# A mixture-of-experts block that runs each expert on its own 160 token slots instead of on all 1024 tokens

**Trace summary.** One profiled execution on the slowest core, in us unless ns is written; L12 is line 12 of the kernel. 1 busy time (PEld: TensorE's weight loads), 2 busy tenths in 40 slices (PEclk: granted clock), 3 DMA queues, 4 the chain that ended last, 5 costly groups with the idle time before them and its releaser, 6 DMA issues.

```text
span 1107.8 us, 8435 instructions
## 1 busy us (share of the span) xinstructions
PE 946.9 (85%) x2648; PEld 398.8 (36%) x2648; DVE 750.0 (68%) x922; ACT 597.3 (54%) x954; POOL 396.0 (36%) x175
## 2 busy tenths in 40 slices
PE   6697678998999868788897978889898878899997
PEld 2233223444443323333332323333333334644443
DVE  0899955435221279999999999998999884442222
ACT  3776341013444557667585767757576553434444
POOL 1456442000000036575657566575556560000000
PEclk9799879999999989999999999999899899989999
DMA  6001000400000000100000000100000021000000
GB/s 222 0 1 37 1 1 11 160 9 1 0 1 1 0 0 1 37 10 0 10 11 36 1 0 10 38 10 0 10 1 1 0 103 50 1 1 0 1 1 20
DMA packets 5565, 22.11 MB, mean 20 GB/s; under 512 B 1136, under 2 KB 1264, under 8 KB 4656
## 3 DMA queue, kind: packets, MB, share of 16 engines
q1 hardware_dynamic: 5520, 21.57, 5.4%
HBM read 21.05 MB, written 0.52 MB: 19 GB/s over the span
## 4 chain that ended last, share of the span: by engine, by line
PE 51%; DVE 24%; issue 12%; ACT 12%; POOL 0%; DMA 0%; SPq 0%; DVEq 0%; ACTq 0%
DVE arena L1064 11%; PE bank L605 10%; PE bank L629 9%; DVE bank L1057 7%; PE bank L381 6%; PE bank L425 6%; PE bank L570 3%; PE bank L565 2%; ACT ffw L815 2%; PE bank L408 2%; PE bank L692 1%; ACT ffw L809 1%; PE bank L412 1%; PE bank L387 1%; ACT L793 1%
## 5 line engine op out<-in xcount | busy, mean ns | idle before, releaser
L1064 DVE TENSOR_TENSOR_SCAN arena<-ffw,bank 128x512 f32<-128x512 f32 x320 | 371.8, 1203 | 1.1 <-ACT ffw L809 0.5
L1343 POOL TENSOR_TENSOR arena<-arena,ffw 128x1024 f32<-128x1024 f32 x80 | 188.5, 2357 | 154.3 <-DVE arena L1064 117.6
L1343 POOL TENSOR_TENSOR KE_mid<-arena,ffw 128x1024 f32<-128x1024 f32 x80 | 188.6, 2358 | 142.1 <-DVE arena L1064 132.6
L1057 DVE TENSOR_TENSOR bank<-arena,bank 128x512 f32<-128x512 f32 x320 | 203.4, 681 | 21.6 <-PE bank L408 21.2
L815 ACT ACTIVATE ffw<-bank 128x512 f32<-128x512 f32 x160 | 95.0, 594 | 216.1 <-PE bank L412 215.9
L809 ACT ACTIVATE ffw<-arena,negA 128x504 f32<-128x504 f32 x320 | 208.2, 706 | 0.3
L425 PE MATMUL bank<-KE_mid,const 128*128 128x512 f32 x320 | 155.0, 613 | 4.2 <-POOL KE_mid L1343 4.2
L425 PE MATMUL bank<-arena,const 128*128 128x512 f32 x320 | 154.1, 613 | 0.0
L629 PE MATMUL bank<-arena,ffw 128*128 128x512 f32 x256 | 132.1, 598 | 3.7 <-ACT arena L942 3.6
L605 PE MATMUL bank<-X,ffw 128*128 128x512 f32 x256 | 133.2, 603 | 0.0
L408 PE MATMUL bank<-parts,bc_sel 96*128 96x512 bf16 x160 | 63.9, 399 | 76.8 <-DVE bank L1057 76.8
(11 more groups left out here) (153 smaller groups left out, 947.8 us busy)
## 6 DMA issues: line engine op xcount, KB each, us to landing
ffw<-in_w SPq DMA_DIRECT2D x4, 2048.0 KB, 11.7
wconv<-in_conv_w SPq DMA_DIRECT2D x5, 512.0 KB, 4.7
late<-in_late SPq DMA_DIRECT2D x10, 256.0 KB, 2.6
early<-in_early SPq DMA_DIRECT2D x5, 499.0 KB, 3.8
pio<-in_pin SPq DMA_DIRECT2D x1, 1024.0 KB, 11.6
pio<-in_pout SPq DMA_DIRECT2D x1, 1024.0 KB, 13.8
bc_sel<-in_bc_sel SPq DMA_DIRECT2D x1, 768.0 KB, 9.2
X<-in_x SPq DMA_DIRECT2D x1, 512.0 KB, 4.0
```

What stands on the lines that cost most here:

```text
L1057: V.tensor_tensor(DBU[:, c], DU[h][:, c], BB, ALU.mult).then_inc(dbu_ready, 1)
L1064: V.tensor_tensor_scan(H[n % H_RING][:, c], DA[:, n % DA_RING, c], DBU[:, c], 0.0, ALU.mult, ALU.add).then_inc(scan_done, 1)
L1343: G_.tensor_tensor(G[n % G_RING], H[n % H_RING], CS[n % CS_RING].unsqueeze(1).broadcast_to([P, CH, HALF]), ALU.mult).then_inc(g_ready, 1)
```

**Starting point.**

| what | us |
|---|---|
| median of 3 runs | 1114.8 (1109.93 to 1117.86) |
| the profiled execution, its own time | 1109.56 |
| its span in the trace | 1107.8 |
| TensorE matmul busy | 946.9 (85% of the span) |
| VectorE busy | 750.0 (68%) |
| ScalarE busy | 597.3 (54%) |
| GpSimd busy | 396.0 (36%) |
| chain of waits: TensorE, VectorE, ScalarE | 51%, 24%, 12% of the span |

**Reference program.**

```python
T, E, F, CAP = 1024, 8, 512, 160
probs = softmax(tokens @ gate_w)
mask1 = one_hot(argmax(probs), E)                       # [T, E]
pos = cumsum(mask1, axis=0) - 1
sec_mask = mask1[:, :, None] * one_hot(pos, CAP)        # [T, E, CAP]
combine_weights = probs[:, :, None] * sec_mask
expert_input = einsum('tec,td->ecd', sec_mask, tokens)
h = relu(einsum('ecd,edf->ecf', expert_input, w1))
expert_output = einsum('ecf,efd->ecd', h, w2)
out = einsum('tec,ecd->td', combine_weights, expert_output)
```

**Modification.** The first expert block no longer runs all experts on all tokens. A router finds each token's expert and, by a product with a triangular matrix of ones, its place in that expert's queue. VectorE builds one-hot masks of 128 tokens x 1280 slots, and TensorE multiplies the transposed tokens by them, which gathers the tokens into 8 x 160 slots (`dispatch`). Each expert then runs on its 160 columns. The second product is taken with the hidden columns as weights, so that outputs lie as slots x features, and ten tiles of such outputs are multiplied by one-hot masks of 128 slots x 512 tokens (`combine`) to bring them back to tokens. The probability of each token's expert multiplies the result. `norm_and_prepare` comes behind the block as a whole. The second expert block keeps its form.

```diff
+MO_STEPS = ["max", "shift", "sum", "recip", "prob", "top", "below", "key", "index", "mask", "placed", "place", "over", "base", "slot",
+            "tail", "past", "main", "moved", "packed"]
+SLOTS = NE * CAP
+SLOT_COLS = [(0, 512), (512, 1024), (1024, SLOTS)]
+TAIL = CAP - P
+TILES = [0, 1, 2, 3, 8, 4, 5, 6, 7, 9]
+M_RING = 3
...
# sync
+                if k == 0:
+                    sp.dma_start(iota, ins["iota"].unsqueeze(0).broadcast_to([P, SLOTS])).then_inc(ld_iota, 16)
...
# tensor
+                def positions():
+
+                    pe.wait_ge(mo_vec, mo_step("mask"))
+                    pos = bank[:, 6, PAIRS * NE:2 * PAIRS * NE]
+                    mm(pos, tri, mo_m, start=True, stop=False)
+                    for j in range(PAIRS - 1):
...
+                def dispatch(j):
+
+                    pe.wait_ge(mo_mask, j + 1)
+                    pe.wait_ge(mo_xte, j // 4 + 1)
+                    for b, (lo, hi) in enumerate(SLOT_COLS):
+                        last = mm(bank[:, b, 0:hi - lo], XT[:, j * P:(j + 1) * P], MASK[j % M_RING][:, lo:hi],
+                                  start=(j == 0), stop=(j == PAIRS - 1))
+                    last.then_inc(mo_disp, 1)
+
+                def spread_tokens(col, banks):
                     for j in range(PAIRS):
+                        last = mm(bank[:, banks[j // 4], j % 4 * P:(j % 4 + 1) * P], col[:, j:j + 1].broadcast_to([P, P]), ident,
+                                  start=True, stop=True)
...
+                def first_product(u):
+                    e, hp = divmod(u, 2)
...
+                    if u >= 2:
+                        pe.wait_ge(mo_act, u - 1)
+                    for c in range(2):
+                        f = 2 * hp + c
+                        last = mm(bank[:, 3 + u % 2, c * CAP:(c + 1) * CAP], w1[:, e, f * P:(f + 1) * P], XD[:, e * CAP:(e + 1) * CAP],
+                                  start=True, stop=True)
+                    last.then_inc(mo_h, 1)
+
+                def second_product(u):
+
+                    e, hp = divmod(u, 2)
+                    pe.wait_ge(mo_act, u + 1)
+                    q = e % 4
+                    for c in range(2):
+                        f = 2 * hp + c
+                        h = HE[u % 2][:, c * CAP:(c + 1) * CAP]
+                        mm(bank[:, 5 + e // 4, q * P:(q + 1) * P], h[:, 0:P], w2[:, e, f], start=(f == 0), stop=(f == FC - 1))
+                        last = mm(bank[q * TAIL:(q + 1) * TAIL, TAIL_BANK[e // 4], 0:P], h[:, P:CAP], w2[:, e, f],
+                                  start=(f == 0), stop=(f == FC - 1))
+                    last.then_inc(mo_w2, 1)
+
+                def combine(h):
+                    for i, k in enumerate(TILES):
...
+                        last = mm(bank[:, h], EO[:, k], half(PUT[k], h), start=(i == 0), stop=(i == len(TILES) - 1))
+                    last.then_inc(mo_out, 1)
...
+                turn(0)
+                ln_centre(1, 1, R, (xa_res, 2))
+                logits(0)
+                ln_variance(1, 1, bank[:, 2])
+                pe.wait_ge(ln_out, 4)
+                logits(1)
+                turn(1)
+                positions()
+                for j in range(PAIRS):
+                    dispatch(j)
+                    if j == 3:
+                        pe.wait_ge(mo_vec, mo_step("packed"))
+                        spread_tokens(mo_packed, (5, 6))
+                    if j == 4:
+                        spread_tokens(mo_top, (7, 3))
+                pe.wait_ge(mo_bce, 4)
+                pe.wait_ge(ld_ff0, 32)
+                for u in range(2 * NE + 1):
+                    if u < 2 * NE:
+                        first_product(u)
+                    if u:
+                        second_product(u - 1)
+                for h in range(2):
+                    combine(h)
+
+            def norm_and_prepare():
+                ln_centre(2, 0, R, (mo_sum, 1))
+                ln_variance(2, 0, bank[:, 0])
+                ln_centre(2, 1, R, (mo_sum, 2), bank[:, 3])
+                ms(2, 0)
+                ln_variance(2, 1, bank[:, 1])
+                for c in range(CH):
+                    conv(2, 0, c, 1)
+                for c in range(CH):
+                    z(2, 0, c)
+                xproj(2, 0)
+                for c in range(CH):
+                    dt(2, 0, c)
...
-            mlp(0, 3, ld_ff0, norm_and_prepare)
-            pe.wait_ge(vec_prep, vec_step(2, "du1"))
-            layer_norm(2, R, [None, (ff_sum, 2 * NE)], halves=(1,))
+
+            experts()
+            norm_and_prepare()
...
# scalar
+                for u in range(2 * NE):
+                    act.wait_ge(mo_h, u + 1)
+                    if u >= 2:
+                        act.wait_ge(mo_w2, u - 1)
+                    A(HE[u % 2], bank[:, 3 + u % 2, 0:2 * CAP], ACT.Relu).then_inc(mo_act, 1)
+                    if u == 8:
+                        made(0)
+                made(1)
...
# vector
+                def mask(j):
+                    vec.wait_ge(ld_iota, 16)
+                    if j >= M_RING:
+                        vec.wait_ge(mo_disp, j - M_RING + 1)
+                    V.tensor_scalar(MASK[j % M_RING], iota, mo_slot[:, j:j + 1], None, ALU.is_equal).then_inc(mo_mask, 1)
...
+                for h in range(2):
+                    for k in TILES:
+                        V.tensor_scalar(half(PUT[k], h), half(PLACE, h), const[:, C_SLOT + k:C_SLOT + k + 1], None, ALU.is_equal).then_inc(mo_put, 1)
+                vec.wait_ge(mo_bce, 4)
+                for h in range(2):
+                    vec.wait_ge(mo_out, h + 1)
+                    V.tensor_tensor(half(PROB, h), bank[:, h], half(PROB, h), ALU.mult).then_inc(mo_gated, 1)
+                    vec.wait_ge(mo_gated, h + 1)
+                    V.tensor_tensor(half(R, h), half(X, h), half(PROB, h), ALU.add).then_inc(mo_sum, 1)
```

More of the change, by code:

```diff
@@ L71 @@
 C_CENTRE = C_NEG + 1
-C_COLS = C_CENTRE + P
+C_TRI = C_CENTRE + P
+C_EXP = C_TRI + P
+C_SLOT = C_EXP + NE
+C_COLS = C_SLOT + len(TILES)
 BF16_ONE = 0x3F80
@@ L185, in decoder @@
         minus_one = const[:, C_NEG:C_NEG + 1]
+        tri = const[:, C_TRI:C_TRI + P]
+        expert_id = const[:, C_EXP:C_EXP + NE]
         head_mask = const[:, C_HM:C_HM + 16]
@@ L221, in decoder @@
         g_res = carve(TOK)
+        at[0] = 4 * TOK
+        EO = carve(len(TILES) * P).rearrange("p (k d) -> p k d", d=P)
+        PLACE, PROB = carve(TOK), carve(TOK)
+        at[0] = 4 * TOK + 4 * TOK + 4 * PAIRS * NE + 3 * PAIRS
+        mo_lt, mo_m = carve(PAIRS * NE), carve(PAIRS * NE)
+        mo_top, mo_idx, mo_ps, mo_over, mo_base, mo_slot, mo_tail, mo_past, mo_main, mo_packed = (carve(PAIRS) for _ in range(10))
+        at[0] = 23 * HALF
+        MASK = [carve(SLOTS) for _ in range(M_RING)]
+        XD = carve(SLOTS)
+        HE = [carve(2 * CAP) for _ in range(2)]
+        iota = carve(SLOTS)
+        XT = KE_mid[:, 3 * TOK:4 * TOK]
+        PUT = [gate_bc[:, 1 + k] for k in range(7)] + [KE_mid[:, k * TOK:(k + 1) * TOK] for k in range(3)]
         def ln_tiles(k, h):
@@ L277, in decoder @@
         ff_h, ff_act, ff_gate, ff_out, ff_gated, ff_sum = (sem(f"ff_{x}") for x in ("h", "act", "gate", "out", "gated", "sum"))
+        mo_xt, mo_xte, mo_lg, mo_exp, mo_vec, mo_pos, mo_mask, mo_disp, mo_bc, mo_bce = (
+            sem(f"mo_{x}") for x in ("xt", "xte", "lg", "exp", "vec", "pos", "mask", "disp", "bc", "bce"))
+        mo_xe, mo_xe1, mo_h, mo_act, mo_w2, mo_eoe, mo_put, mo_out, mo_gated, mo_sum, ld_iota = (
+            sem(f"mo_{x}") for x in ("xe", "xe1", "h", "act", "w2", "eoe", "put", "out", "gated", "sum", "iota"))
         m_out, m_res, x0_saved = sem("m_out"), sem("m_res"), sem("x0_saved")
@@ L285, in T, with mo_step @@
             return s * NST + n
+        def mo_step(name):
+            return MO_STEPS.index(name) + 1
         def wait(eng, s, v):
@@ L530, in prep_alone, with ln_centre @@
                     dt(s, h, c)
-            def ln_centre(k, h, src, ready):
+            def ln_centre(k, h, src, ready, xc=None):
                 pe.wait_ge(*ready)
-                mm(bank[:, 6 + h], centre_w, half(src, h), start=True, stop=True).then_inc(ln_xc, 1)
+                mm(bank[:, 6 + h] if xc is None else xc, centre_w, half(src, h), start=True, stop=True).then_inc(ln_xc, 1)
             def ln_variance(k, h, out):
@@ L580, in _, with experts, turn, logits @@
                     ln_variance(1, 0, WK[1])
[L582 to L590, removed]
-                    for j in range(PAIRS):
[L592 to L597, removed]
+            def experts():
+                def turn(q):
+                    for o in range(4):
+                        j = 4 * q + o
+                        last = nc.tensor.transpose(bank[:, 3 + q, o * P:(o + 1) * P], X[:, j * P:(j + 1) * P], ident)
+                    last.then_inc(mo_xt, 1)
+                def logits(q):
+                    for j in range(4 * q, 4 * q + 4):
```

(197 more changed lines are left out.)

100 lines of the change are left out of this document (25 added, 75 removed).

**Estimate beforehand.** TensorE was taken as the bound in this stretch: 60 us of columns replace 110, and the summed chain reaches the next scan at 352, some 45 us earlier. Predicted 1071 us, range 1060 to 1088.

**Effect.** New time over old: 0.9709, so faster.

| | before | after |
|---|---|---|
| median, us | 1113.22 (4 runs, 1109.93 to 1117.86) | 1082.74 (4 runs, 1075.86 to 1083.16) |
| ratio, 95% interval | | 0.9709 [0.9655, 0.9763] |
| the profiled execution / its span | 1109.56 / 1107.8 | 1082.58 / 1080.7 |
| TensorE, VectorE, ScalarE busy | 946.9, 750.0, 597.3 | 919.7, 734.0, 565.0 |

The kernel is 30.5 us faster.

A forecast was written before the change was run, and what follows sets the result against it.

The forecast's parts named there:

- 110 us for the dense products: First expert block before the change: 128 products over 512 columns, 0.86 us each for two passes, make 110 us.
- What was hidden becomes a chain: Behind the first expert block: route, place, dispatch, experts, combine, norm, prepare run in sequence; scan still starts some 45 us earlier.
- the preparation alone at 22 us: Preparation of the next scan with nothing beside it: 26.1 us in the opening, about 22 at full clock.
- the opening's slow passes: Kernel opening, 7.37 to 33.45 us: a pair of passes took 2.09 us instead of 0.86, taken as low clock.
- Dispatch, spreads and combine by columns: New block at 1.68 ns a column for both passes: dispatch 17.2 us, spreads 3.4, combine 17.2.
- Experts, "22.4 us of columns, with waits for the Relu about 26": Expert loop of the new block: first products 8.6 us and second 13.8, about 26 with waits for the Relu.
- The milder miss: Passes of 128 to 160 columns can't hide weight loads; 192 loads in series add 20 us, to 1090.
- Routing, "8 us": Start of the new block: more but narrow steps than the earlier routing's 7.0 us, with positions behind; 8 us, to 259.
- the rival of a low clock: Short waits keep TensorE at low clock through the block; its 60 us become 120 or more, near 1135; slower 0.02.
- Everything behind it is unchanged: All stages behind the scan's start are unchanged and should move with it, some 45 us earlier.

**Why the prediction was right, and where it was 12 us off.**

The forecast was 1071 us (1060 to 1088) and faster; measured were 1082.74, a ratio of 0.9709 [0.9655, 0.9763]. The direction held, and so did the mechanism, fewer columns on TensorE against new chains of waits; single terms of the sum were too small, and one of them, the expert loop, for a cause that the forecast didn't have.

**The main cause of the gain** is the fewer columns on TensorE. With only the preparation moved behind the block and all experts on all tokens, the kernel took 1111.72 us against 1113.86, ratio 0.9985 [0.9967, 1.0004], and its block 151.0 us, where the kernel before has 152.0. The whole change brings the block to 119.7 us. Up to the layer norm behind the block the two differ by 123.6 - 91.4 = 32.2 us, and behind it both need about 28. So the gain comes from running each expert on 160 columns, less the routing, dispatch and combine that this needs. The forecast's 110 us for the dense products are 64 first and 64 second products at 0.86 us; the 128 of the row that it names are the passes of the first products alone.

**What was hidden becomes a chain: right, but no loss.** The forecast had the preparation alone at 22 us behind a layer norm of 5; the trace has 23.4 behind 4.8. It had been read from the opening of the kernel, where a pair of passes took 2.09 us and the convolutions 9.59; here the mean square's pair still took 2.06, at a granted clock of 0.52, the convolutions 6.95 at 1.00, as the 6.9 of the forecast. In the kernel that only had the preparation moved, the pair took 1.14 at 1.00 and the preparation 22.5. The forecast put the opening's slow passes down to a low clock; the trace gives the opening a granted clock of 1.00 (0 to 24.5 us), so that isn't shown. In the kernel before, TensorE was busy for 136.4 of the block's 146.1 us up to the last expert; moving the same work out from beside the experts shortened them by 22.5 us, 16.5 of them TensorE's own busy time.

**Dispatch, spreads and combine by columns: right where the clock was full.** Forecast were 17.2, 3.4 and 17.2 us at 1.68 ns a column for both passes. Combine took 17.36, the spreads 3.56. Dispatch took 20.15: its first 24 passes ran at a granted clock of 0.76 and took 11.54 us, where they took 8.59 at 1.00 in a kernel with six extra products in the waits ahead of them.

**Experts, "22.4 us of columns, with waits for the Relu about 26": the step that failed.** The loop took 33.1 us. The waits for the Relu that the term allowed for were not there; TensorE was busy in all of it at full clock. What the term lacked is the price of changing the weight width. The loop alternates weights of 128 columns (first product, and the first 128 slots of the second) with weights of 32 (the last 32 slots). A pair of passes over 128 columns took 0.22 us behind a pair of its own shape, 0.34 going down to 32 columns, 0.42 going back to 128, and the first product took 0.74 instead of 0.55. That is 0.12 + 0.20 us for each change there and back, twice a step, 16 steps: about 10 us. With 128-column weights throughout, the same number of passes took 23.5 us, 9.6 less; with the products grouped so that a step changes shape half as often, 28.1. The Trainium skill, "TensorEngine Tiling (Array Packing)", section "Key Properties", says that a change of tiling mode, and not just of the tile, drains TensorE. If the passes with 32-column weights are such a mode, these traces agree that the change has a price, 0.12 and 0.20 us here; they don't show whether it is a drain.

**The milder miss that was named, weight loads that a short pass can't hide (+20 us), pointed at the right place with the wrong reason.** The spread passes, 128 columns with 128-column weights, took 1.78 us for 16, 0.111 each, so the loads are hidden, if only just: in the kernel before 16 passes over 8 columns, nearly all load, took 0.106 each. And larger weights made the loop faster, not slower: 23.5 us, 1.1 above its columns.

**Routing, "8 us": it took 10.6**, from the layer norm's end to the first dispatch pass. TensorE waits there for narrow VectorE steps of 0.17 to 0.24 us one behind the other, and its granted clock was 0.50, that is 1.2 of 2.4 GHz: the second group of logits took 1.89 us, the first 0.79 just behind the dense products that come before the block. With extra products in the waits they took 1.07, and positions fell by 1.65; without these 2.5 us routing would be at about 8.2, an estimate, near the 8 of the forecast. So the rival of a low clock was real in part: up to 5.4 us in routing and dispatch, and not the 60 us that it would have cost in the whole block, since the loop and combine ran at full clock. The Trainium skill, "TensorE: Matmul & The Clock Gate", in "What's actually happening", says that half clock is the default state and activity lifts it; the stretch of short products with waits at 0.50 and the dense loop at 1.00 agree.

**"Everything behind it is unchanged": right for the ten scans** (523.3 us in both). The second mixing part took 51.1 us at a granted clock of 0.90 instead of 47.8 at 0.99, 3.3 us that no edit explains; in the profiles of four variants of the two kernels it took 47.8 or 49.5. It need not belong to the change: of the changed kernel's own executions one took 1075.86 us, at a mean granted clock of 0.952, and the profiled one 1082.58 at 0.940. Why the clock differs was not tried.

Together: expert loop +7.1, routing +2.6, dispatch with its copies +2.9, a block that starts 1.3 us later, preparation and layer norm +1.2, the clock of the second mixing part +3.3, in all 18 us by the traces. The forecast started from the median of before, 5.2 us above the execution that was profiled, and was set a little above its sum; so 12 us are left between forecast and median. That these two offsets took some 6 us off the miss is luck, as is the execution that was profiled; every term that missed by more than 1 us missed to the slow side.

**What to carry to other kernels.**

When a wide product is cut into many short ones, count the changes of weight width along TensorE's program, not only the columns, and group passes of one width; in a trace, a pass that is slow only behind another width at full clock is the sign. Before paying for, or mourning, work hidden beside a stage, see which engine bounds the stage: here TensorE was the bound, and hidden work cost about what it did in the open (22.5 us beside, 21.5 behind). A dense stage replaced by a chain of small steps can also start its next dense stage at a lower granted clock (here 0.76 for the first dispatch passes), so price its first passes at that clock.

**What was not expected of the hardware.**

- A change between 128-column and 32-column weights cost about 0.12 us down and 0.20 us back at a granted clock of 1.00, on the way back nearly as much as a pair of passes over 128 columns (0.22 us).
- A weight load of 128 columns is hidden almost fully behind a pass over 128 columns: 0.111 us a pass in the spreads, where 512 columns take 0.43. There is little to spare: with 128-column weights throughout, the loads were busy for 23.25 of the loop's 23.48 us.
- Products put into waits raised the granted clock of the first dispatch passes from 0.76 to 1.00 and took 3 us off them, but in the same kernel a later stage, the convolutions, fell from 1.00 to 0.78 and gave back 2 us; whether the one follows from the other is not shown.
